# A graph stream's elu split between VectorE and ScalarE, and the routing of two batches around the last graph norm

### Which function is being tuned?

```python
def gat_layer(x, adj, W, a_self, a_neigh, b):      # 8 heads of 32, per graph of 256 nodes
    feat = jnp.einsum('nf,hfo->hno', x, W)
    e = jnp.einsum('hno,ho->hn', feat, a_self)[:, :, None] + jnp.einsum('hno,ho->hn', feat, a_neigh)[:, None, :]
    e = jax.nn.leaky_relu(e, 0.2) + MASK_VAL * (1.0 - adj)[None, :, :]
    alpha = jax.nn.softmax(e, axis=-1)
    out = jnp.einsum('hnm,hmo->hno', alpha, feat) + b[:, None, :]
    return jax.nn.elu(jnp.transpose(out, (1, 0, 2)).reshape(out.shape[1], -1))

x = _layernorm(x + attn(x))
x = _layernorm(x + gat_layer(gat_layer(ctx, x, *layer0), x, *layer1))
gate_probs = jax.nn.softmax(x @ gate_w + gate_b, axis=-1)
weights, selected = jax.lax.top_k(gate_probs, 2)
x = _layernorm(x + experts(x, weights, selected))
```

### Which lines change?

ScalarE takes over the bias add of the elu (now an Identity activation that reads PSUM) and its negative part (Relu of the negated value, then an exponential of the negated result), in steps 0 and 4 of a layer, after the copy of that step; VectorE keeps only the final combination. The logits of batch 2 move on TensorE from step 66 to step 67, behind the last aggregation; on VectorE the logits of batch 2 are read in step 69, and its choice and slots move behind the last graph norm, the slots behind the reading of batch 3's logits. Batches with an odd number use the PSUM bank SB[0] for routing instead of OB. GpSimd clears sel and brow before the scatters of the last two batches instead of after them.

```diff
@@ -352,6 +352,10 @@
+        def route_bank(b):
+
+            return (OB, SB[0])[b % 2]
+
         def s_bank(b, k):
@@ -636,6 +640,9 @@
             inverse_root(norm_x2(3), 2, 2)
+            pool.wait_ge(x2_ready, B)
+            nc.gpsimd.memset(sel[:, :, :], 0.0).then_inc(sel_clear, 1)
+            nc.gpsimd.memset(brow[:, :], 0.0).then_inc(sel_clear, 1)
             for b in range(2, B):
@@ -667,9 +674,6 @@
-            pool.wait_ge(x2_ready, B)
-            nc.gpsimd.memset(sel[:, :, :], 0.0).then_inc(sel_clear, 1)
-            nc.gpsimd.memset(brow[:, :], 0.0).then_inc(sel_clear, 1)
             pool.wait_ge(sel_clear, 2)
@@ -773,10 +777,6 @@
                         fifth((k + 1) // 2)
-                    if r == 1 and li >= 1:
-                        elu_exp(li - 1, 0)
-                    if r == 5 and li >= 1:
-                        elu_exp(li - 1, 1)
                     for b, g, u in slots[:2]:
@@ -785,6 +785,8 @@
                         copy_maxima(b)
+                    if r in (0, 4) and 1 <= li <= len(LAYERS):
+                        elu_parts(li - 1, r // 4)
                     if r == 0 and 1 <= li < len(LAYERS):
@@ -795,7 +797,7 @@
                         copy_x2(X2_STEP[k - 1])
-                    if k - 4 in X2_STEP and k < UNITS or k == 67:
+                    if k - 4 in X2_STEP and k < UNITS or k == 70:
                         route_exp(X2_STEP[k - 4] if k < UNITS else 2)
@@ -804,13 +806,19 @@
-            def elu_exp(li, g):
+            def elu_parts(li, g):
+                act.wait_ge(agg_done, 2 * li + g + 1)
+                wait(act, h_ready, 2 * li + g)
+                nc.scalar.activation(zb[:, :], ps[:, MB, S * g:S * g + S], ACT.Identity, bias=bT[:, LAYERS[li][1], g:g + 1]
+                                     ).then_inc(z_drained, 1)
+                act.wait_ge(z_drained, 2 * li + g + 1)
+                nc.scalar.activation(zm[:, :], zb[:, :], ACT.Relu, scale=-1.0).then_inc(zneg, 1)
                 act.wait_ge(zneg, 2 * li + g + 1)
-                nc.scalar.activation(zm[:, :], zm[:, :], ACT.Exp).then_inc(zexp, 1)
+                nc.scalar.activation(zm[:, :], zm[:, :], ACT.Exp, scale=-1.0).then_inc(zexp, 1)
...
                 act.wait_ge(x2_turned, b + 1)
-                nc.scalar.activation(x2T[:, :, :], ps[:, OB, :].rearrange("p (a d) -> p a d", a=2), ACT.Copy
+                nc.scalar.activation(x2T[:, :, :], ps[:, route_bank(b), :].rearrange("p (a d) -> p a d", a=2), ACT.Copy
                                      ).then_inc(x2T_ready, 1)
@@ -1027,14 +1035,6 @@
-            def elu_in(li, g):
-                dve.wait_ge(agg_done, 2 * li + g + 1)
-                wait(dve, h_ready, 2 * li + g)
-                nc.vector.tensor_scalar(zb[:, :], ps[:, MB, S * g:S * g + S], bT[:, LAYERS[li][1], g:g + 1], None, ALU.add
-                                        ).then_inc(z_drained, 1)
-                dve.wait_ge(z_drained, 2 * li + g + 1)
-                nc.vector.tensor_scalar(zm[:, :], zb[:, :], 0.0, None, ALU.min).then_inc(zneg, 1)
-
             def elu_out(li, g):
@@ -1055,17 +1055,15 @@
                         elu_out(li - 1, r // 4)
+                    if k == 69:
+                        route_logits(2)
                     if r == 6 and li + 1 < len(LAYERS):
...
                         n_turned(li + 1)
-                    if 1 <= li <= len(LAYERS) and r in (0, 4):
-                        elu_in(li - 1, r // 4)
                     if r == 6 and li >= 1 and LAYERS[li - 1][1] == 1:
...
                     if r == 0 and li >= 2 and LAYERS[li - 2][1] == 1:
-                        if k == STEPS - 1:
-                            route_slots(2)
                         graph_norm(LAYERS[li - 2][0])
@@ -1088,14 +1086,9 @@
                             route_slots(X2_STEP[k - 7])
-                    if k == 66:
-                        route_logits(2)
-                    if k == 67:
-                        route_choose(2)
-
             def route_logits(b):
                 dve.wait_ge(logit_ready, b + 1)
-                nc.vector.tensor_tensor(lg[:, :, :], ps[:, OB, 0:2 * E].rearrange("p (t e) -> p t e", t=2),
+                nc.vector.tensor_tensor(lg[:, :, :], ps[:, route_bank(b), 0:2 * E].rearrange("p (t e) -> p t e", t=2),
                                         bc(gb[:, :], 1, 2), ALU.add).then_inc(logits_read, 1)
@@ -1124,9 +1117,9 @@
-                link(nc.vector.tensor_tensor(pos[:, :, :], ps[:, OB, 0:2 * E].rearrange("p (t e) -> p t e", t=2),
+                link(nc.vector.tensor_tensor(pos[:, :, :], ps[:, route_bank(b), 0:2 * E].rearrange("p (t e) -> p t e", t=2),
                                              bc(run[:, :], 1, 2), ALU.add))
-                nc.vector.tensor_tensor(run[:, :], run[:, :], ps[:, OB, 2 * E:3 * E], ALU.add).then_inc(ranks_read, 1)
+                nc.vector.tensor_tensor(run[:, :], run[:, :], ps[:, route_bank(b), 2 * E:3 * E], ALU.add).then_inc(ranks_read, 1)
                 link(nc.vector.tensor_tensor(pos[:, :, :], pos[:, :, :], bc(stride_e, 1, 2), ALU.add))
@@ -1179,7 +1172,9 @@
             steps()
+            route_choose(B - 2)
             route_logits(B - 1)
+            route_slots(B - 2)
             route_choose(B - 1)
@@ -1520,22 +1515,20 @@
                             ranks(X2_STEP[k - 6])
-                    if k == 66:
+                    if k == 67:
                         logits(2)
-                    if k == 68:
-                        ranks(2)
...
                 pe.wait_ge(x1_ready, B)
-                wait(pe, ranks_read, b)
-                turn(ps[:, OB, :], x2[:, 2 * b:2 * b + 2, :]).then_inc(x2_turned, 1)
+                wait(pe, ranks_read, b - 1)
+                turn(ps[:, route_bank(b), :], x2[:, 2 * b:2 * b + 2, :]).then_inc(x2_turned, 1)
...
                     for k in range(2):
-                        ins = nc.tensor.matmul(ps[:, OB, E * i:E * i + E], x2T[:, k, 128 * i:128 * i + 128], gw[:, k, :],
+                        ins = nc.tensor.matmul(ps[:, route_bank(b), E * i:E * i + E], x2T[:, k, 128 * i:128 * i + 128], gw[:, k, :],
                                                start=(k == 0), stop=(k == 1))
@@ -1543,11 +1536,11 @@
                 pe.wait_ge(logits_read, b + 1)
-                nc.tensor.matmul(ps[:, OB, 0:E], before[:, :], chosen[:, 0, :], start=True, stop=True)
-                nc.tensor.matmul(ps[:, OB, E:2 * E], before[:, :], chosen[:, 1, :], start=True, stop=False)
-                nc.tensor.matmul(ps[:, OB, E:2 * E], ones_b[:, :], chosen[:, 0, :], start=False, stop=True)
-                nc.tensor.matmul(ps[:, OB, 2 * E:3 * E], ones_b[:, :], chosen[:, 0, :], start=True, stop=False)
-                nc.tensor.matmul(ps[:, OB, 2 * E:3 * E], ones_b[:, :], chosen[:, 1, :], start=False, stop=True
+                nc.tensor.matmul(ps[:, route_bank(b), 0:E], before[:, :], chosen[:, 0, :], start=True, stop=True)
+                nc.tensor.matmul(ps[:, route_bank(b), E:2 * E], before[:, :], chosen[:, 1, :], start=True, stop=False)
+                nc.tensor.matmul(ps[:, route_bank(b), E:2 * E], ones_b[:, :], chosen[:, 0, :], start=False, stop=True)
+                nc.tensor.matmul(ps[:, route_bank(b), 2 * E:3 * E], ones_b[:, :], chosen[:, 0, :], start=True, stop=False)
+                nc.tensor.matmul(ps[:, route_bank(b), 2 * E:3 * E], ones_b[:, :], chosen[:, 1, :], start=False, stop=True
                                  ).then_inc(rank_ready, 1)
@@ -1578,6 +1571,7 @@
             logits(B - 1)
+            ranks(B - 2)
             ranks(B - 1)
...
             pe.wait_ge(tab_ready, 3)
```

### What did one profiled run look like?

How to read it: one execution, slowest core, us unless ns; L and a number is a source line. 1 busy time by engine, 2 the same in 40 slices (tenths; PEclk the granted TensorE clock), 3 DMA queues, 4 the chain that set the end, 5 groups by cost and what they waited for, 6 DMA issues and landing times.

```text
span 626.1 us, 12529 instructions
## 1 busy us (share of the span) xinstructions
PE 432.8 (69%) x4017; PEld 287.0 (46%) x4018; DVE 417.3 (67%) x1116; ACT 300.6 (48%) x752; POOL 262.1 (42%) x324
## 2 busy tenths in 40 slices
PE   5745877596677886659965665444119999999930
PEld 3512344244444554435543443222117887788820
DVE  4949546547689678998478997935544565565527
ACT  1310531275166993548838585631127556665610
POOL 6000000147266685647669799991400221222112
PEclk9958799599766998879976756555559999999985
DMA  8331200062002323000009100000654666566433
GB/s 235 93 87 35 64 2 1 31 179 67 28 1 71 125 82 131 2 2 1 3 7 343 56 17 18 17 17 1 203 213 175 248 235 228 222 243 243 168 96 132
DMA packets 34681, 64.52 MB, mean 103 GB/s; under 512 B 4788, under 2 KB 27140, under 8 KB 31300
## 3 DMA queue, kind: packets, MB, share of 16 engines
q1 hardware_dynamic: 31384, 57.70, 27.9%
q0 software_dynamic: 1872, 5.13, 2.3%
q10 hardware_dynamic: 1380, 1.12, 0.6%
HBM read 30.49 MB, written 9.20 MB: 63 GB/s over the span
## 4 chain that ended last, share of the span: by engine, by line
PE 40%; DVE 23%; POOL 11%; ACT 8%; issue 7%; DMA 7%; SPq 2%; ACTq 1%; POOLq 0%; DVEq 0%
PE ps L1606 9%; DVE w L931 6%; POOL work L621 6%; PE ps L1381 5%; PE ps L1619 5%; ACT w L721 3%; POOL x_rows L610 3%; PE ps L1621 3%; DVE work L1018 2%; PE ps L1399 2%; POOL grv L618 2%; ACT work L737 2%; PE ps L1455 2%; DVE work L1025 2%; DMA KS<-k_parts 2%
## 5 line engine op out<-in xcount | busy, mean ns | idle before, releaser
L621 POOL TENSOR_SCALAR work<-work,grv 128x256 f32<-128x256 f32 x128 | 142.6, 1124 | 6.3
L931 DVE TENSOR_REDUCE w<-ps 128x2 f32<-128x512 f32 (+1 forms) x96 | 63.1, 686 | 39.9 <-PE ps L1315 35.5
L618 POOL TENSOR_TENSOR grv<-psums,mone 128x2 f32<-128x2 f32 x64 | 48.6, 760 | 72.0 <-ACT work L737 71.6
L1455 PE MATMUL ps<-ident,work 128*128 128x128 f32 x256 | 54.9, 354 | 30.0 <-POOL work L621 25.7
L849 ACT ACTIVATE work<-ps,b1T 128x128 f32<-128x128 f32 x184 | 52.1, 365 | 44.4 <-PE ps L1606 43.7
L721 ACT ACTIVATE w<-ps 128x512 f32<-128x512 f32 x96 | 54.2, 604 | 37.1 <-PE ps L1354 25.3
L746 ACT ACTIVATE work<-ps 128x512 f32<-128x512 f32 x64 | 38.4, 600 | 62.6 <-PE ps L1455 62.6
L1018 DVE SCALAR_TENSOR_TENSOR work<-ps,sself,work 128x256 f32<-128x256 f32 x128 | 55.6, 475 | 19.2 <-ACT work L731 18.9
L737 ACT ACTIVATE work<-work,mx 128x256 f32<-128x256 f32 x128 | 63.9, 507 | 9.3 <-DVE mx L1025 9.0
L1217 DVE TENSOR_TENSOR work<-work 128x512 f16<-128x512 f32 x46 | 31.8, 692 | 45.7 <-ACT work L854 45.7
L1619 PE MATMUL ps<-w,work 128*128 x184 | 61.1, 379 | 0.2 <-DVE work L1217 0.2
(11 more groups left out here) (195 smaller groups left out, 902.5 us busy)
## 6 DMA issues: line engine op xcount, KB each, us to landing
w<-in_w SPq DMA_DIRECT2D x14, 1024.0 KB, 6.9
KS<-w SPq DMA_DIRECT2D x12, 1024.0 KB
work<-w SPq DMA_DIRECT2D x11, 1024.0 KB, 4.6
work<-x_rows SPq DMA_DIRECT2D x23, 129.0 KB, 2.0
work<-in_w SPq DMA_DIRECT2D x2, 1024.0 KB, 8.2
w<-y_rows SPq DMA_DIRECT2D x8, 256.0 KB, 4.3
q_parts<-w SPq DMA_DIRECT2D x8, 192.0 KB, 2.8
w<-q_parts SPq DMA_DIRECT2D x8, 192.0 KB
```

The costliest lines, as they stand in the source:

```text
L618: nc.gpsimd.tensor_tensor(grv[:, n % 2, :], psums[:, n % RING, :], mone[:, :], ALU.pow).then_inc(recip_ready, 1)
L621: ins = nc.gpsimd.tensor_scalar(es[:, n % RING, i, :], es[:, n % RING, i, :], grv[:, n % 2, i:i + 1], None, ALU.mult)
L931: nc.vector.tensor_reduce(o, ps[:, s_bank(b, k), :].rearrange("p (h j) -> p h j", h=w), AX.X, ALU.max, negate=True).then_inc(s_free, 1)
L1455: ins = nc.tensor.transpose(ps[:, pb_bank("p", n), c0:c0 + 128], es[:, n % RING, i, 128 * jt:128 * jt + 128], ident[:, :])
```

### What were the times without the change?

| | us |
|---|---|
| median of three runs | 631.04 (627.12 to 631.25) |
| the profiled execution, its time | 628.02 |
| its span | 626.1 |
| PE busy | 432.8 (69%) |
| VectorE busy | 417.3 (67%) |
| ScalarE busy | 300.6 (48%) |
| GpSimd busy | 262.1 (42%) |

### What did the forecast say?

The prediction took alternating VectorE, TensorE and ScalarE to bound the kernel to 360 us, GpSimd's scaling to 423 us, then a serial tail. Gains of 2 and 4 us, together 6 off 631.04, gave 625.0 us, range 619.0 to 631.0.

### What happened to the run time?

Change in run time: -1.4%.

The changed kernel takes 620.98 us (median of four runs, 620.51 to 622.12) against 629.33 us for the kernel before in the same comparison: ratio 0.9858, 95% interval 0.9825 to 0.9891. That is 8.35 us less. The profiled execution took 620.51 us.

The account below looks back on a forecast made before the run.

Parts of the forecast that it names:

- the tail: From 423 us, serial through last elu, graph norm and routing into the expert stage: 4.3 - 1 + 0.7 = 4 us gained.
- the first term: Up to about 360 us: moving the elu's bias add and minimum from VectorE to ScalarE gains a net 2 us.
- the shared stretch: Up to about 360 us, graph stream beside attention: VectorE, TensorE and ScalarE take turns in the chain; net gain 2 us.
- ScalarE's added work: Up to about 360 us: two more operations of about 0.42 us and two dependences each time, some 11 us, partly on the chain.
- the way to 638 us: Slower case, chance 0.10: ScalarE's 11 us up to 360 us all land on the chain, VectorE's freed time does not.
- The stretch from 360 to 423 us: GpSimd's scaling holds the chain there, so nothing moved between VectorE and ScalarE shortens it.
- forecast 4.3 us earlier: After 423 us: last aggregation ahead of batch 2's logits, so ScalarE's three elu operations end near 428.2 instead of 432.55 us.
- the forecast 1 us: After 423 us: batch 2's slots come back on the chain, costing 1 us.
- the early clearing: After 423 us: ScalarE's pads, last at 458.63 us, no longer queue behind GpSimd's late clearing, 0.7 us gained (estimate).

### Why was the prediction wrong in size?

The forecast was 625.0 us, 6 us less than before, made of 2 us where the graph stream shares the core with attention and 4 us in the tail. The change gave 8.35 us (620.98 against 629.33, ratio 0.9858). The two parts, each run by itself, gave 0.9927 for the elu on ScalarE and 0.9918 for the routing; together they make 0.9846 if they multiply, so the parts very nearly add up. The gain thus has two causes of about equal size: VectorE's time and waits in the elu (624.8 us with the elu alone moved, against 629.1), and the order of the routing in the tail (624.6 us with the routing alone changed). The forecast stood at 1% below the time before; the change came to 1.4%.

**The step that failed is the first term: a net of 2 us in the shared stretch.** It set ScalarE's added work, some 11 us and partly on the chain, against VectorE's freed 9.4 us and its 15.2 us of waiting for ScalarE, and counted a net of 2 us without working out how much of either lay on the chain. Measured, the term was about twice as large or more: the elu's move took 3.8 us more off the time than the routing alone did (0.9858 against 0.9918, each good to about 0.3%), and GpSimd's reciprocals, one for each of the stream's units 0 to 63, came 5.9 us earlier at unit 14, 8.4 us at unit 47, where that stretch ends, and 5.2 us at unit 63. The main cause is that VectorE sets the pace there: the bias add and the minimum stood, 0.72 us at the first half layer, between VectorE and the score maxima that empty TensorE's banks. From 100 to 360 us TensorE's scores waited 19.4 us for these maxima before and 15.4 us with the elu alone moved to ScalarE, which took 624.8 us against 629.1; with idle VectorE work put back at each of those places (0.77 us at the first) they waited 19.8 us, the kernel took 634.5 us against 630.2 for the kernel before, and nothing of the gain was left. The relief is worth something only if ScalarE has the elu ready: with the same three operations issued one step later, behind the copy of the features, VectorE waited 25.2 us for them instead of 11.7, and the kernel took 632.2 us. And the earlier place without the relief is worth nothing: 631.1 us with only the exponential moved forward, as ScalarE then waited 13.5 us for VectorE's minimum. In both of these kernels TensorE's scores waited more than 20 us for the maxima. Each of the two undone alone costs all that the pair gains.

The Trainium skill, Perfetto Trace Analysis, section Optimizing Scalar/DVE Operations, says that moving work from VectorE to ScalarE may make sense where VectorE is saturated. No run here has VectorE saturated: with it busy 67% of the span the move paid 0.7%, and it cost 0.5% when the same work stood a step later in ScalarE's queue.

**ScalarE's added work** was feared to land on the chain, the way to 638 us. The kernel with VectorE's time put back is the nearest to that case, as little more than ScalarE's additions and their early place separates it from the kernel before: it is 0.57% (0.25 to 0.88%) slower, about 3.6 us. The idle work also lengthened GpSimd's scalings, by some 4 us in all (estimate from their durations), and no run shows how much of the 3.6 us is due to that. So the fear may have had some ground; in the change it was outweighed.

**The stretch from 360 to 423 us** was said to be GpSimd's and beyond the change's reach. It was GpSimd's, but not neutral: the lead fell from 8.4 us at unit 47 to 5.2 us at unit 63, and with the elu alone moved from 6.7 to 4.2 us. The same VectorE pass that splits the experts' weights lay otherwise over GpSimd's scaling: in the changed kernel three pairs of scalings took 4.22, 4.11 and 3.49 us instead of 1.83, and one reciprocal 2.87 us instead of 0.74, 8.5 us more in all; before, three pairs of 3.49, 3.22 and 4.19 us and a reciprocal of 2.17 us make 6.8 us. The difference would make 1.6 of the 3.1 us; the rest is not traced.

**The tail** was put at 4 us and gave 4.9 us in the profile: from the last reciprocal to the first expert transposition 43.70 us before, 38.80 us after. With only the routing changed it was 39.00 us, with only the elu moved 41.90 us, so here the two parts do not add up. The order was as forecast: the aggregation ahead of batch 2's logits, the last exponential done 7.9 us after that reciprocal's start instead of 12.3 us (forecast 4.3 us earlier, measured 4.4 us), batch 2's choice hidden, and the tables done 9.3 us earlier (443.52 instead of 452.78 us). From the last exponential to the tables it took 20.6 us instead of 20.2: batch 2's slots put 0.95 us more between the exponential of batch 3's logits and VectorE's sum over it, near the forecast 1 us, and part of that came back elsewhere. From the tables to the first expert transposition it took 10.3 us instead of 11.2, as ScalarE's pads were all issued 4.7 us after the tables instead of 5.9: 0.9 us, where the early clearing had been credited with 0.7 us. So 4.4 less 0.4 and 0.9 more make the 4.9 us.

**The experts' part** was taken as unchanged. It was 2.2 us longer in the changed kernel's profile: the first 22 of the 23 tiles kept a lead of 9.9 us, then the landing of one of the last stores took 4.36 us where it had taken 2.41 us. The other kernels' profiles have 163.0 to 165.2 us for this part, against 162.2 us before and 164.4 us after, so this belongs to the landing of that profile and is no effect shown of the change.

The lines for it, from the chain of waits of the kernel before and of the changed kernel (start, duration, what):

```profile
594.57 2.41 DMA y_rows<-work,dest
```

```profile
584.63 4.36 DMA y_rows<-work,dest
```

The granted clock of TensorE, which goes between 0.50 (1.2 GHz) and 1.00 (2.4 GHz), does not explain the lead. Most of the lead arises from 166 to 200 us, where the mean was 0.63 before, 0.80 in the changed kernel and 0.75 with the elu alone moved; but it was 0.80 too with the routing alone changed and with the elu a step later, and these two led by only 1.7 and 1.9 us at unit 14 and by 0.1 us at unit 15, where the other two led by 5.4 and 5.3 us. From 200 to 300 us it was 0.90 before, 0.95 in the changed kernel, and again 0.90 with the elu alone moved, which still led by 6.7 us at unit 47. The 1.6 us between those two leads may lie there; no run shows it.

What stays open: how 7.9 us of VectorE's work, put back between 100 and 360 us, comes to cost its full length there (8.8 us of lead at unit 47; over the whole kernel 11.7 us were put back, and the ratios of 1.0057 and 0.9927 are about 8.2 us apart), although VectorE is idle for a fourth of that stretch. TensorE's wait for the maxima grew by 4.4 us with it, and the first elu shows VectorE's delay handed to TensorE's scores and back; the later ones were not followed one by one, and the part of GpSimd's lengthened scalings is not known.

### What carries over to other kernels?

Time taken from an engine that empties another one's banks can be worth about its full length even where that engine is busy for only 67% of the span (here 7.9 us put back took 8.8 us of lead); look at what stands right behind the work that is moved. The work must also arrive early on the engine that takes it: ahead of that engine's own waits, in a step before the consumer asks for it. Test the move and the place apart, since either alone can come out as a loss.

### What did the runs show of the hardware?

A pass of VectorE over two tiles in SBUF held up GpSimd for about its whole length. In the changed kernel, GpSimd's pair of scalings, 1.83 us when alone, and VectorE's pass beside the first of these two pairs:

```profile
354.79 4.22 POOL L625 TENSOR_SCALAR work<-work,grv 128x256 f32<-128x256 f32 x2
...
415.83 1.83 POOL L625 TENSOR_SCALAR work<-work,grv 128x256 f32<-128x256 f32 x2
```

```profile
356.02 2.28 DVE L927 SCALAR_TENSOR_TENSOR w<-w 128x2048 f16<-128x2048 f32 x1
```

1.83 and 2.28 make 4.11 us; the pair took 4.22 us. The Trainium skill, SBUF — State Buffer, section SBUF: two separate sides, says that VectorE with two SBUF inputs and GpSimd share a port pair as an exclusive lock, and that the loser waits for the whole instruction; this trace agrees in the length, with 2.39 us lost beside a pass of 2.28 us; by its starts, which are rough on GpSimd, the scaling that lost had begun 0.3 us ahead of the pass.
